# Building a dense adjacency matrix: tiles paired in windows of 20 destinations, begun by a matmul

### Which function is being tuned?

```python
def _L0_gnn_ref(x, edge_index, batch, W1, b1, W2, b2):
    src, dst = edge_index
    for l in range(4):
        agg = segment_sum(x[src], dst, num_segments=n)
        h = x + agg
        h = maximum(h @ W1[l] + b1[l], 0.0)
        x = h @ W2[l] + b2[l]
    return x
...
x = layernorm(x + L0(x, edge_index))      # then three relational layers
```

### Which lines change?

Two tiles make a window, which has one bank: 20 destinations from the first one of its even tile on, columns in the order destination, source block. The odd tile's matmul begins the bank (500 columns, `start=True`), the even one's adds 300 columns (12 destinations), and a third adds 25 columns: those edges of the odd tile of the window before that have this window's first destination. Window w has bank w mod 4. ScalarE copies each window's 500 columns to `adj` at the destination that a register gives, 20 destinations wide, and clears nothing; a later window overwrites what it shares with an earlier one. Three small transfers load the first destinations; a mask of 2 x 25 columns per four tiles (`pieces`) is new, as are some checks of the edge list on GpSimd. The integer arithmetic for banks and turns is gone, and each block of `adj` is 8 columns wider.

```diff
+WINDOWS = TILES // 2
+WPG = FG // 2
+FBANKS = 4
+AHEAD = FNB * WPG
+WN, WN_EVEN, SPAN = 20, 12, 11
+WCOLS, WCOLS_EVEN = WN * BLOCKS, WN_EVEN * BLOCKS
+NAP = NA + 8
...
 # TensorE
             with pe.Fori(0, FIT) as k:
-                _, turns_ = nc.values_load_multi_w_load_instructions(
-                    fturn_i[0:1, bass.ds(k, 1), :] ...)
                 for q in range(FNB):
-                    if q % 2 == 0:
-                        _, places = nc.values_load_multi_w_load_instructions(
-                            fplace_i[0:1, bass.ds(k * (FNB // 2) + q // 2, 1), :] ...)
                     pe.wait_ge(foh_ready, k * FNB + (q + 1))
-                    pe.wait_ge(zeroed, turns_[q] & COUNT_MASK)
-                    for j in range(FG):
-                        at_ = 2 * (q % 2 * FG + j)
-                        nc.tensor.matmul(acc[:, bass.ds(places[at_], FCOLS)], flo[:, q, :, j], foh[:, q, j, 0:FCOLS],
+                    for w in range(WPG):
+                        bank = ((q * WPG + w) % FBANKS) * KB
+                        pe.wait_ge(flushed, k * AHEAD + (q * WPG + w + 1))
+                        odd, even = 2 * w + 1, 2 * w
+                        nc.tensor.matmul(acc[:, bank:bank + WCOLS], flo[:, q, :, odd], foh[:, q, FOH_AT[odd]:FOH_AT[odd] + WCOLS],
+                                         start=True, stop=True, skip_group_check=True)
+                        nc.tensor.matmul(acc[:, bank:bank + WCOLS_EVEN], flo[:, q, :, even], foh[:, q, FOH_AT[even]:FOH_AT[even] + WCOLS_EVEN],
                                          start=False, stop=True, skip_group_check=True)
-                        nc.tensor.matmul(acc[:, bass.ds(places[at_ + 1], FCOLS)], flo[:, q, :, j], foh[:, q, j, FCOLS:2 * FCOLS],
+                        g, before = (q, odd - 2) if w else ((q - 1) % FNB, FG - 1)
+                        o = FOH_PIECES + (before // 2) * BLOCKS
+                        nc.tensor.matmul(acc[:, bank:bank + BLOCKS], flo[:, g, :, before], foh[:, g, o:o + BLOCKS],
                                          start=False, stop=True, skip_group_check=True).then_inc(fstep_done, 1)
...
 # ScalarE
-            def copy_out(i, r, end):
-                hold(act, fstep_done, (end & COUNT_MASK) + AHEAD)
-                nc.scalar.activation(adj[:, :, bass.ds(i * (TURN * 2 * FB) + r * 2 * FB, 2 * FB)] ..., fslots[r % FSLOTS] ..., ACT.Copy).then_inc(flushed, 1)
-                hold(act, flushed, i * TURN + (r + 1))
-                nc.scalar.activation(fslots[r % FSLOTS], zerob[:, 0:FCOLS] ..., ACT.Copy).then_inc(zeroed, 1)
...
+            with act.Fori(0, WINDOWS // WIN_TURN) as i:
+                _, bases = nc.values_load_multi_w_load_instructions(
+                    bases_i[0:1, bass.ds(i * WIN_TURN, WIN_TURN)], ...)
+                for r in range(WIN_TURN):
+                    bank = (r % FBANKS) * KB
+                    hold(act, fstep_done, i * WIN_TURN + (AHEAD + r + 1))
+                    hold(act, flushed, i * WIN_TURN + (FBANKS + r))
+                    nc.scalar.activation(adj[:, :, bass.ds(bases[r], WN)], acc[:, bank:bank + WCOLS].rearrange("p (n h) -> p h n", h=BLOCKS),
+                                         ACT.Copy).then_inc(flushed, 1)
...
 # VectorE
+            dve.wait_ge(ends_in, ENDS_IN)
...
             with dve.Fori(0, FIT) as k:
                 for q in range(FNB):
-                    dve.wait_ge(fstep_done, k * AHEAD + (q + 1) * FG)
+                    dve.wait_ge(fstep_done, k * AHEAD + (q * WPG + 3))
                     nc.vector.tensor_tensor(flo[:, q, :, :], node_iof[:, :, :], ..., ALU.is_equal)
                     for j in range(FG):
-                        last = nc.vector.tensor_scalar(foh[:, q, j, :], col_io, fkey[:, bass.ds(k * AHEAD + q * FG + j, 1)], None, ALU.is_equal)
-                    last.then_inc(foh_ready, 1)
+                        n_ = WCOLS if j % 2 else WCOLS_EVEN
+                        nc.vector.tensor_scalar(foh[:, q, FOH_AT[j]:FOH_AT[j] + n_], col_io[:, 0:n_], fkey[:, ...], None, ALU.is_equal)
+                    nc.vector.tensor_tensor(foh[:, q, FOH_PIECES:FOH_PIECES + WPG * BLOCKS] ..., col_piece ..., pieces[:, ...] ...,
+                                            ALU.is_equal).then_inc(foh_ready, 1)
```

More of the change, by code:

```diff
@@ L81 @@
 FIT = TILES // (FG * FNB)
[L82 to L87, removed]
+WINDOWS = TILES // 2
[5 more added lines that the diff above has]
+NAP = NA + 8
+FOH_AT, FOH_PIECES, FOH = (0, 304, 808, 1112), 1616, 1680
+TAIL_AT, TAIL_FIRST = NA - 16, NA - 16 - WN
+EARLY_WINDOWS = WINDOWS - 3
+WIN_TURN = 16
 COUNT_MAX = 255
+ENDS_IN = 6 * 16
 COUNT_MASK = 1023
@@ L101 @@
 CHECKW = 25 + 24 + TILES
-assert max(TILES, PAIRS) <= COUNT_MASK and FSTEPS == TILES
-assert all(f * 171 >> 10 == f // (2 * FSLOTS) for f in range(FBLOCKS + 1))
+assert TILES <= COUNT_MASK and FIT * FG * FNB == TILES and WINDOWS % WIN_TURN == 0 and WCOLS <= 512
+assert N - 1 + WN <= NAP and FOH_AT[1] >= WCOLS_EVEN and FOH_AT[3] + WCOLS <= FOH_PIECES and FOH_PIECES + WPG * BLOCKS <= FOH
 assert TQ * TC == TILES and WIDE == 2 * FB * R1 and TURNS == BLOCKS and (BLOCKS - 1) * P < NA <= NP
@@ L219, in gnn @@
         row_k = carve([TQ, 8])
-        LOWA = -(-used[0] * 2 // NA)
+        LOWA = -(-used[0] * 2 // NAP)
         xn = carve([P, BLOCKS, D])
@@ L237, in gnn @@
         assert 4 * TW <= NB * G * P
-        LOWB = -(-used[0] * 2 // NA)
+        LOWB = -(-used[0] * 2 // NAP)
         assert LOWB < 10
@@ L284, in gnn @@
         xo = carve([P, 3, D])
-        assert used[0] <= BLOCKS * NA // 2
+        assert used[0] <= BLOCKS * NAP // 2
         used[0] = 0
@@ L297, in gnn @@
         sel_m = carve([TQ, TC, STEPS], BF16)
-        ends_m = carve([TQ, TC, PAIRS], BF16)
         key_q = carve([TQ, TW])
-        ends_at = carve([TQ, TC])
+        piece_q = carve([TQ, WPG, P])
+        next_i = carve([TQ, WPG], I32)
+        next_f = carve([TQ, WPG])
         step_io = carve([P, WSTEPS])
-        IW = WSTEPS + P + TC + 1 + 2 * FCOLS
+        IW = WSTEPS + P + TC + 1 + WCOLS
         iota_i = carve([P, IW], I32)
[L304 to L314, removed]
         edge_i = carve([1, 2, WSTEPS + SPT], I32)
@@ L363, in gnn @@
         assert o2 + TILES <= NP + PARTS3 * NP // 2
[L364 to L369, removed]
+        o3 = o2 + TILES
+        turn_i = feat[0:1, o3:o3 + 2 * WSTEPS].bitcast(I32).rearrange("p (k s) -> p k s", k=2)
+        turn_f = feat[0:1, o3 + 2 * WSTEPS:o3 + 4 * WSTEPS].rearrange("p (k s) -> p k s", k=2)
+        bs_f, ts_f = (feat[:, o3 + k * WSTEPS:o3 + (k + 1) * WSTEPS] for k in (4, 5))
+        bases_i = feat[0:1, o3 + 6 * WSTEPS:o3 + 6 * WSTEPS + WINDOWS].bitcast(I32)
+        assert o3 + 6 * WSTEPS + WINDOWS <= NP + PARTS3 * NP // 2
+        t1 = TILES // 2
+        t2 = t1 + WCOLS // 2
+        t3 = t2 + WINDOWS // 2
+        t4 = t3 + 16
+        CHECKS_OUT = CHECKW + 3 + 3 + WINDOWS + WINDOWS - 1
+        temp = sb("temp", [P, 3 * KB])
+        assert t4 + CHECKS_OUT <= 3 * KB and BLOCKS <= 32
         unc = temp[:, 0:2 * KB].rearrange("p (i b f) -> p i b f", i=2, f=D)
         split = temp[:, 2 * KB:3 * KB]
-        fplace_i = temp[0:1, 0:t1].bitcast(I32).rearrange("p (g w) -> p g w", g=FIT * FNB // 2)
-        fturn_i = temp[0:1, t1:t2].bitcast(I32).rearrange("p (i w) -> p i w", i=FIT)
-        col_io = temp[:, t3:t4].bitcast(I16)
+        flow = temp[:, 0:t1].bitcast(BF16)
+        col_io = temp[:, t1:t2].bitcast(I16)
+        pieces = temp[:, t2:t3].bitcast(BF16)
+        col_piece = temp[:, t3:t4].bitcast(BF16)[:, 0:BLOCKS]
+        check_out = temp[0:1, t4:t4 + CHECKS_OUT]
         walk1 = temp[0:1, 0:2 * TILES].bitcast(I32).rearrange("p (i w) -> p i w", w=2)
@@ L421, in gnn @@
         node_ps = acc[:, NODES_BANK * KB:NODES_BANK * KB + P]
-        fslots = [acc[:, i * 2 * KB:(i + 1) * 2 * KB].rearrange("p (k c) -> p k c", k=2)[:, :, 0:FCOLS]
-                  for i in range(FSLOTS)]
         pads_set = sem("pads_set")
@@ L694, in every_tile, with every_window @@
                 return bass.AP(dst.tensor, dst.offset + at_, [[TILES * P, 1], [P, n]])
+            def every_window(at_, n):
+                return bass.AP(dst.tensor, dst.offset + at_, [[TW, n], [2 * P, WPG], [1, 1]])
+            sp.dma_start(next_i[0:TQ - 1, :], every_window(2 * P, TQ - 1)).then_inc(ends_in, 16)
+            sp.dma_start(next_i[TQ - 1:TQ, 0:1], dst[FULLQ * TW + 2 * P:FULLQ * TW + 2 * P + 1].rearrange("(q e) -> q e", q=1)).then_inc(ends_in, 16)
+            sp.dma_start(bases_i[:, :], bass.AP(dst.tensor, dst.offset, [[TILES * P, 1], [2 * P, WINDOWS]])).then_inc(ends_in, 16)
             sp.dma_start(firsts_i, every_tile(0, TILES)).then_inc(ends_in, 16)
@@ L895, in _ @@
             pool.wait_ge(checks_set, 6)
+            o_pairs, o_steps, o_ends = CHECKW + 6, CHECKW + 6 + WINDOWS, CHECKW + 3
+            nc.gpsimd.tensor_tensor(check_out[:, o_pairs:o_pairs + WINDOWS], lasts_f[:, 1::2], firsts_f[:, 0::2], ALU.subtract)
```

(99 more changed lines are left out.)

38 lines of the change are left out of this document (13 added, 25 removed).

### What did one profiled run look like?

How to read it: one execution, slowest core, us unless ns; L and a number is a source line. 1 busy time by engine, 2 the same in 40 slices (tenths; PEclk the granted TensorE clock), 3 DMA queues, 4 the chain that set the end, 5 groups by cost and what they waited for, 6 DMA issues and landing times.

```text
span 2719.1 us, 32229 instructions
## 1 busy us (share of the span) xinstructions
PE 1467.8 (54%) x7630; PEld 1028.2 (38%) x7755; DVE 939.2 (35%) x2174; ACT 630.7 (23%) x1678; POOL 1356.5 (50%) x1567
## 2 busy tenths in 40 slices
PE   5666999999626666655774243333334323232233
PEld 3444454454425555444553132322323223232232
DVE  9877221226513333323343332332333212121122
ACT  3777000000112232222331233333334000000000
POOL 4000167500256555554533666666665566666664
PEclk9999999999768787777787666767667655665566
DMA  1000011002312222222222122222222211111111
GB/s 26 0 0 5 16 11 10 6 1 49 86 42 77 76 90 76 83 75 67 73 85 74 45 67 63 65 66 68 60 66 67 52 48 46 50 47 47 49 48 39
DMA packets 126215, 137.46 MB, mean 51 GB/s; under 512 B 80273, under 2 KB 97433, under 8 KB 123000
## 3 DMA queue, kind: packets, MB, share of 16 engines
q0 software_dynamic: 40896, 81.94, 12.0%
q1 hardware_dynamic: 85240, 54.54, 6.6%
HBM read 91.88 MB, written 44.52 MB: 50 GB/s over the span
## 4 chain that ended last, share of the span: by engine, by line
PE 36%; another core or an unknown queue 26%; issue 23%; DVE 9%; ACT 4%; DVEq 1%; POOL 1%; ACTq 0%; DMA 0%; POOLq 0%; SPq 0%
PE acc L1320 15%; PE acc L1591 6%; PE acc L1518 6%; PE acc L1488 5%; DVE feat L2037 1%; ACT adj L1789 1%; DVE adj L2025 1%; PE acc L1210 1%; PE acc L1212 1%; ACT adj L1713 1%; ACT acc L1717 1%; PE misc L1256 1%; POOL adj L1002 1%; DVE adj L2374 1%
## 5 line engine op out<-in xcount | busy, mean ns | idle before, releaser
L1002 POOL DMA_INDIRECT adj<-table,adj x832 | 792.0, 952 | 476.8 <-issue 241.0
L1002 POOL DMA_INDIRECT adj<-tablex,adj x416 | 392.8, 944 | 366.1 <-ACT adj L1766 166.7
L1591 PE MATMUL acc<-adj 128*128 x1760 | 329.2, 352 | 453.1 <-issue 247.8
L1591 PEld LDWEIGHTS acc<-adj 128*128 128x128 f32 x1760 | 298.9, 259 | 438.0 <-issue 437.5
L1320 PE MATMUL acc<-adj,feat 128*128 (+2 forms) x2031 | 401.3, 353 | 13.2 <-issue 9.4
L1518 PE MATMUL acc<-adj 128*128 128x128 f32 x1664 | 259.6, 320 | 79.8 <-issue 58.7
L1518 PEld LDWEIGHTS acc<-adj 128*128 128x128 f32 x1664 | 247.4, 232 | 116.0 <-issue 115.7
L2025 DVE TENSOR_TENSOR adj<-acc,drel 128x768 f32<-128x768 f32 (+1 forms) x148 | 138.4, 945 | 414.9 <-remote 285.4
L1320 PEld LDWEIGHTS acc<-adj,feat 128*128 (+1 forms) x2100 | 185.9, 98 | 217.5 <-issue 13.4
L1789 ACT ACTIVATE adj<-adj 128x128 f32<-128x128 f32 x832 | 261.9, 388 | 22.4 <-DVEq L2628 18.6
L1464 PE MATMUL acc<-ident,adj 128*128 128x128 f32 x48 | 21.6, 450 | 435.4 <-issue 327.4
(11 more groups left out here) (351 smaller groups left out, 1425.3 us busy)
## 6 DMA issues: line engine op xcount, KB each, us to landing
table<-adj SPq DMA_DIRECT2D x24, 1024.0 KB
adj<-table,adj POOLq DMA_INDIRECT x834, 2.2
table<-adj SPq DMA_DIRECT2D x25, 512.0 KB
adj<-tablex,adj POOLq DMA_INDIRECT x416
table<-adj SPq DMA_DIRECT2D x25, 64.0 KB
out_dram<-adj SPq DMA_DIRECT2D x24, 64.0 KB
temp<-in_x_dram SPq DMA_DIRECT2D x4, 256.0 KB, 3.3
wrel<-node_rep SPq DMA_DIRECT2D x16, 64.0 KB
```

Of the source, the lines that this page charges most:

```text
L1002: pool.indirect_dma_start(ring[:, p_, 0:D], None, rows_, bass.IndirectOffsetOnAxis(ap=gidx[:, p_:p_ + 1], axis=0)).then_inc(msgs_in[third_ ...
L1591: last = nc.tensor.matmul(acc[:, bass.ds(blk[s], width)], hot[:, c, j, :], ring_flat[:, bass.ds(place[s], width)], start=False, stop=True, ...
```

### How fast was the old version?

| what | us |
|---|---|
| time, median of 3 runs | 2307.1 |
| profiled execution: span | 2719.1 |
| integer arithmetic on VectorE for banks and turns, within the setup | from 22.6 to 32.2 |
| build: first mask starts | 40.8 |
| build: last bank pair copied out, cleared | 269.6, 270.5 |
| idle time of ScalarE ahead of its copies, of TensorE ahead of its matmuls in the build | 59.9, 74.0 |

### What was expected?

ScalarE's copies were to bound the new build: 146 us plus 10 for loads, about 156, and 2 for the diagonal, 158 against 229 before. Saving 71 us from 2307 gave 2236 us, range 2220 to 2262.

### Faster or slower?

Faster: a run takes 2.4% less time than it did.

The changed kernel takes 2251.98 us (median of 4 runs, 2251.39 to 2253.47) against 2307.48 us: 55.5 us less, a ratio of 0.976 with a 95% interval of 0.9747 to 0.9774.

What follows compares the result with a forecast made beforehand.

Steps and rivals of the forecast that it cites:

- The build is a stage by itself, and what it loses the end loses: Adjacency build, 40.82 to about 270 us, some 229 us: nothing later overlaps it, so its saving reaches the kernel's end.
- Three engines take turns holding the build; gone are 98 clearings (82.5 us), and VectorE's masks shrink: Build before: VectorE masks, ScalarE clearings and TensorE waits hold it; clearings (82.5 us) and TensorE's register loads go, masks narrow.
- VectorE 1.36 us for four tiles, 142 us in all (the product is 141), close under the bound: VectorE's masks in the new build: 0.33 + 0.90 + about 0.13 us, 104 times, close under ScalarE.
- ScalarE is the bound, 208 copies of about 0.70 us: New build: 0.59 us per copy, 0.09 us wait for the one before, plus its matmuls; 208 times, 146 us.
- twelve pauses for loads: ScalarE's register loads in the new build: thirteen loads of sixteen bases were to add an estimated 10 us.
- the diagonal: End of the new build: the diagonal was to take 2 us behind the last copy.
- The setup gives nothing: Setup: VectorE loses 9.6 us of slot arithmetic, but GpSimd's walk and small transfers also hold it up; nothing counted.
- The way to the other side, a slow transposed copy: ScalarE's copies from PSUM taking 1.05 us with waits would fill 229 us: 2307 us or slightly more; slower given 0.03.

### Why was the prediction right in size and wrong on what held the build before?

The prediction was 2236 us with 2220 to 2262; measured were 2251.98. Its steps in turn.

*The build is a stage by itself, and what it loses the end loses.* Right: the identity is added 54.6 us sooner (269.93 to 215.31 us), and the kernel ends 55.5 us sooner.

*Three engines take turns holding the build; gone are 98 clearings (82.5 us), and VectorE's masks shrink.* This step failed. It set three engines side by side, put figures on ScalarE's and VectorE's parts, and named TensorE's register loads without a price. The main cause of the measured gain is TensorE's part: before, it loaded bank numbers and turns into registers between its matmuls, 52 loads of 1.10 us and 26 of 0.33 us, 66 us of its queue, and waited on the loaded pair numbers. With this taken away from the kernel before (banks in a fixed order, constant counts to wait for, all columns as they were; ScalarE's few register loads went as well, and the pairs were 104 instead of 98) it took 2258.7 us: 49.4 us less, where the whole change gives 55.5. With only the clearing cut to 2 columns it took 2297.0 us (10.3 less); with only the masks narrowed 2315.4 us, 8.1 more, of which 7.1 us are the zeroing that this edit needed, and no gain; with both 2303.6 us. With the same bank numbers loaded in eight portions instead of two per 16 tiles it took 2336.6 us, 28.5 more. Only with fixed banks do smaller masks and little clearing count: the three together took 2230.4 us. How the 49.4 us part between the loads and the waits on a loaded number was not tried; that TensorE's pauses of 1.60 and 0.69 us stay the same where clearing and masks are cut speaks for the loads.

The sum could come out near for all that, because it did not subtract parts from the old build: it worked out what would bound the new one.

*VectorE 1.36 us for four tiles, 142 us in all (the product is 141), close under the bound.* Right: it takes 1.39 us, 145 us in all, and when the changed kernel without its register loads had ScalarE relieved further, by weaker waits or by shorter copies, both kernels ended within 0.5 us of one another (2225.1 and 2224.6 us) with VectorE idle for 0.0 us.

*ScalarE is the bound, 208 copies of about 0.70 us.* The bound is right: without its register loads the changed kernel took 9.9 us less, and with copies that wait only for the last but one another 17.0. The size is where most of the miss lies (71 us forecast, 55.5 measured). A copy itself takes close to the 0.59 us of the estimate: 151 of the 208 take 0.59 or 0.60 us and 57 take 0.66 to 0.69, for a cause not found, 613 ns on the mean. The Trainium skill, "ScalarE: Activation LUTs", section "What ACT_TABLE_LOAD costs", states 186 ns plus 0.833 ns for each element of a partition for an ACTIVATE with immediate scale and bias, which makes an estimated 603 ns for 500 columns. The trace agrees, with 613 ns on the mean. But the gap ahead of the next copy is 0.16 us, not the 0.09 us taken from the pair of copy and clearing before. Copy to copy that is (211.94 - 42.01 - 12 x 1.04) / 207 = 0.76 us, where 1.04 us is what a gap of 1.20 us has over 0.16: 0.06 us over the estimate, 208 times 12.5 us. The rest is small: the first copy starts at 42.01 us where the sum began at 40.82 (1.2 us), twelve pauses for loads make 12.5 us instead of 10, and the diagonal ends 2.7 us behind the last copy instead of 2. Together 16.9 us, against 16.5 us by which the build outran its estimate (215.3 us against 40.8 + 158).

*The setup gives nothing.* Not quite, and here the sum had luck. Without its slot arithmetic VectorE begins its masks 2.9 us sooner, and ScalarE's first copy starts 3.1 us sooner (45.12 to 42.01 us), after GpSimd's walk over the destinations, which ends at 40.16 us, and its first register load. The sum also left out the 4.1 us from the first mask to the first copy (37.94 to 42.01 us). The two omissions nearly cancel: 1.2 us of the miss is what remains of them.

*The way to the other side, a slow transposed copy.* It did not come: the usual copy, which reads PSUM across and writes at a loaded column, took 0.59 us, what the straight copies of the kernel before give for this size (between 512 columns in 0.60 and 64 in 0.22 us).

### What carries over to other kernels?

When three engines of a pipeline all seem busy for two thirds to four fifths of a stage and wait for each other by turns, look at the queues, not only at the busy times: a register load is not counted as busy, the profile may put its pause down to a semaphore (here to masks, clearings or matmuls), and the sign of it is a pause of constant length at a constant period (1.60 and 0.69 us every 8.1 us here). Work that is cut on engines which only follow returns as waiting: with 65 us of clearing cut here, ScalarE waited 52 us longer. And where one engine's copies form a chain in which each waits for the one before, price the wait from a pair with the same kind of wait, and if consecutive copies can have disjoint targets, let each wait for the last but one: that took 17.0 us off here, while disjoint targets with the old wait left the gap at 0.17 us.

### What did the runs show of the hardware?

A register load from SBUF took longer the more values it loads: on TensorE 0.33 us for 4 values and 1.10 us for 16, on ScalarE 1.02 us for 16. The Trainium skill, "DMA: Bandwidth & Descriptors", section "Latency and other measured facts", gives a floor of some 600 ns for a `tensor_load`; the loads of 4 values here lie below it, and the measurement decides.

TensorE's clock falls in stretches of the changed kernel's build. Its windows (columns: us, busy us of TensorE, its weight loads, VectorE, ScalarE, GpSimd with counts; granted clock; DMA share; GB/s):

```profile
150.00:211.00 61.00, 44.14 (x221) 19.59 (x219) 51.58 (x215) 45.42 (x74) 0.00 (x0) 0.89 0.00 0
191.60:194.70 3.10, 3.08 (x12) 1.19 (x12) 2.66 (x12) 2.50 (x4) 0.00 (x0) 0.52 0.00 0
195.00:201.00 6.00, 4.29 (x24) 1.93 (x22) 5.80 (x25) 4.85 (x8) 0.00 (x0) 0.99 0.00 0
```

At 0.52 it runs almost all of the stretch at the lower of its two levels, 1.2 GHz. Before the change the granted clock was 1.00 all through the build, and in the changed kernel without ScalarE's register loads it was 0.97 to 1.00. In the stretch at 0.52 the copies of ScalarE, which set the build, started 0.76 to 0.82 us apart, in the stretch at 0.99 behind it 0.74 to 0.85: no cost of the lower clock shows there, and none was measured apart.
